# Rotary preparation beside the last feed-forward pairs, and gate sums laid out by block and broadcast in four parts

**Profiler page.** One profiled execution on the slowest core, in us unless ns is written; L12 is line 12 of the kernel. 1 busy time (PEld: TensorE's weight loads), 2 busy tenths in 40 slices (PEclk: granted clock), 3 DMA queues, 4 the chain that ended last, 5 costly groups with the idle time before them and its releaser, 6 DMA issues. The chain is left out here.

```text
span 1217.4 us, 19888 instructions
## 1 busy us (share of the span) xinstructions
PE 1020.5 (84%) x6123; PEld 595.3 (49%) x6123; DVE 958.1 (79%) x2438; ACT 651.9 (54%) x1083; POOL 512.7 (42%) x748
## 2 busy tenths in 40 slices
PE   6768989997888996575699999999999966688968
PEld 5356777754666875353322222222222234566756
DVE  5358999827999963896799999989999839878462
ACT  3534555523544553232437888987888941364443
POOL 1135544303555431356624455533537614603331
PEclk9979999998999998886559999999999987999979
DMA  6663322243333202000000000000011100000001
GB/s 177 149 186 114 107 70 70 73 135 104 104 108 100 70 1 65 0 1 1 0 1 19 1 18 19 19 35 19 18 52 53 36 24 1 1 1 1 1 1 36
DMA packets 53416, 60.53 MB, mean 50 GB/s; under 512 B 2091, under 2 KB 48083, under 8 KB 53333
## 3 DMA queue, kind: packets, MB, share of 16 engines
q1 hardware_dynamic: 53332, 59.51, 15.8%
HBM read 40.56 MB, written 18.94 MB: 49 GB/s over the span
## 5 line engine op out<-in xcount | busy, mean ns | idle before, releaser
L1950 DVE TENSOR_REDUCE BIG<-PS 128x1 f32<-128x512 f32 x512 | 319.3, 684 | 27.0 <-PE PS L991 25.5
L1447 ACT ACTIVATE MID<-PS 128x1024 f32<-128x1024 f32 x193 | 191.9, 1025 | 35.9 <-PE PS L1001 34.2
L2183 POOL TENSOR_TENSOR MID<-MID 128x256 f32<-128x256 f32 (+1 forms) x128 | 103.4, 810 | 239.8 <-ACT MID L1332 204.0
L991 PE MATMUL PS<-MID 64*128 64x512 bf16 x512 | 165.5, 404 | 6.8 <-DVE BIG L1950 2.7
L1329 ACT ACTIVATE MID<-BIG,GT 128x128 f32 (+13 forms) x112 | 81.1, 724 | 135.6 <-DVE MID L1745 135.1
L775 PE MATMUL PS<-BIG,XNT 128*128 (+4 forms) x384 | 150.9, 505 | 2.5 <-DVE BIG L1814 1.4
L804 PEld LDWEIGHTS PS<-BIG,MID 128*128 128x128 f32 x1152 | 141.9, 196 | 15.3 <-issue 8.4
L804 PE MATMUL PS<-BIG,MID 128*128 (+1 forms) x1152 | 144.9, 281 | 0.5 <-ACT MID L1346 0.3
L794 PE MATMUL PS<-CST,MID 128*128 128x128 f32 x576 | 89.6, 284 | 47.1 <-DVE MID L1777 46.2
L1001 PE MATMUL PS<-MID 64*128 64x512 bf16 x512 | 125.2, 386 | 2.8 <-ACT MID L1447 2.1
L991 PEld LDWEIGHTS PS<-MID 64*128 64x128 bf16 x512 | 38.3, 94 | 172.0 <-DVE BIG L1950 148.9
(11 more groups left out here) (303 smaller groups left out, 1943.7 us busy)
## 6 DMA issues: line engine op xcount, KB each, us to landing
skew<-MID SPq DMA_DIRECT2D x16, 1024.0 KB, 4.7
MID<-skew SPq DMA_DIRECT2D x16, 1024.0 KB, 5.5
BIG<-sums SPq DMA_DIRECT2D x2, 3584.0 KB, 28.2
MT<-in_L_ffn_up_weights SPq DMA_DIRECT2D x5, 512.0 KB, 3.9
NW<-in_L_ffn_down_weights SPq DMA_DIRECT2D x5, 512.0 KB, 3.7
NW<-in_L_ffn_up_weights SPq DMA_DIRECT2D x4, 512.0 KB, 3.6
MT<-in_L_ffn_down_weights SPq DMA_DIRECT2D x4, 512.0 KB, 3.5
skew<-CST SPq DMA_DIRECT2D x2, 512.0 KB, 4.4
```

The lines of the kernel that those rows point to most:

```text
L991: mm(d_bank(D_AT[e]), Q1T[u % 2][rows, h // 2, P * i:P * i + P], KT[u % 2][rows, h // 2, BANK * c:BANK * c + BANK], start=True, stop=True) ...
L1447: nc.scalar.activation(PSLOT[n % NP], slot, ACT.Exp).then_inc(a_left, 1)
L1950: nc.vector.reduce_max(MX[:, u % 2, i, h, c:c + 1], d_bank(n), AX.X).then_inc(d_left, 1)
L2183: ptt(E[:, k, c:c + w], E[:, k, c:c + w], WN[:, T % 2, bass.ds(h, 1), 256 - w:256].rearrange("p o s -> p (o s)"), ALU.mult).then_inc(ew_re ...
```

**Starting point.**

| what | value |
|---|---|
| time, median of 3 | 1220.67 us |
| the profiled execution's own time | 1219.19 us |
| its span in the trace | 1217.4 us |
| TensorE busy | 1020.5 us (84%) |
| VectorE busy | 958.1 us (79%) |
| ScalarE busy | 651.9 us (54%) |
| GpSimd busy | 512.7 us (42%) |
| mean granted TensorE clock | 0.923 |
| row maxima of block B on VectorE, 512 | 319.3 us, 684 ns each |
| broadcasts of `sums`, 3584 KB each | 28.2 us from issue to landing |
| stores of a distance row, 1024 KB each | 4.7 us from issue to landing |
| loads of a skewed row, 1024 KB each | 5.5 us from issue to landing |

**Task.**

```python
# block A: 8 heads of 128, gated causal attention, weights by distance level
g = -softplus(x @ Wg.T + bg);  G = cumsum(g, axis=1)          # gate sums, one per row and head
lam = softplus(x @ Wdl.T + Lparam)                            # 12 levels per row and head
A = (q k^T * scale) * exp(G[t] - G[s]) * lam[t, h, level(t - s)]   # for s <= t
out = layernorm((A @ v) @ Wo.T + x) * ln_g + ln_b
# feed-forward: blockwise fp4 rounding of x and of the hidden rows
h = silu(fp4_linear(x, w_gate)) * fp4_linear(x, w_up);  y = fp4_linear(h, w_down)
# block B: 16 heads of 8, rotary, softmax; keys are also the values
q, kv = rotary(x @ Wq) * 8 ** -0.5, rotary(x @ Wkv)
out = (softmax(q kv^T) @ kv) @ Wout + bout
# then: feed-forward, linear attention, butterfly MLP, distance attention, butterfly MLP
```

**Patch.** Block A: `sums` and `GB` are laid out by block of 128 columns, then by head; the broadcast is cut into four parts (blocks 0, 1, 2 to 3, 4 to 7). The distance row of tile 1 is made on VectorE between the two weight quantisations, and its store and load are put ahead of the two large parts.

Block B: the transposes of groups 0 and 1 and the projections of tiles 0 to 5 are issued around the last two feed-forward pairs, into the banks that gate and up products have left; tiles 0 to 3 are rotated ahead of the last residual, 4 and 5 ahead of the last normalisation. The split runs by groups of four heads: VectorE splits groups 0 and 1, GpSimd groups 2 and 3. The pads are written in three pieces, the addition of the output bias comes later on GpSimd, `rotate_and_split` takes two tiles in each of four steps instead of one in each of six after a first two, and `POOL_FACTORS` changes.

```diff
-POOL_FACTORS = {2: 1, 4: 1, 6: 1, 7: 1, 8: 1, 9: 1, 10: 1, 11: 1, 12: 1, 13: 2, 14: 3, 15: 3}
+POOL_FACTORS = {6: 1, 7: 2, 8: 2, 9: 2, 10: 2, 11: 2, 12: 2, 13: 2, 14: 1, 15: 1}
...
-        GB = BIG[:, 16384:24576].rearrange("p (h s) -> p h s", h=H)
+        GB = BIG[:, 16384:24576].rearrange("p (j h s) -> p j h s", j=NI, h=H)
-        GB_CHUNKS = [(0, 1), (1, NI)]
+        GB_CHUNKS = [(0, 1), (1, 2), (2, 4), (4, NI)]
...
             load_distances(0)
-            for chunk in range(1, len(GB_CHUNKS)):
+            store_distances(1)
+            sums_everywhere(0, 1)
+            load_distances(1)
+            for chunk in range(2, len(GB_CHUNKS)):
                 sums_everywhere(0, chunk)
-            for T in range(1, NT):
+            for T in range(2, NT):
                 store_distances(T)
                 load_distances(T)
...
+        def qk_bank(T):
+            return T % 4 if T < NI else (6, 7, 0, 1)[T % 4]
...
+                    if f == 0 and p == NT // 2 + 1:
+                        for T in (2, 3):
+                            project(T)
                     if p >= 2:
                         down(p - 2)
+                    if f == 0 and p == NT // 2:
+
+                        pe.wait_ge(h_ready, NT // 2)
+                        for g in range(2):
+                            ln_transposes(2, g, 2 + g, XN)
+                        for T in (0, 1):
+                            project(T)
...
+                for T in (4, 5):
+                    project(T)
+                ln_transposes(2, 2, 4, XN)
+                for T in range(6, NI + 4):
+                    project(T)
+                ln_transposes(2, 3, 5, XN)
+                for T in range(NI + 4, NT):
+                    project(T)
...
                         dve.wait_ge(ffw_load, 80)
                         for k in range(2):
                             quantise(0, "w", k)
+                            if k == 0:
+                                distance_row(1)
...
+                        elif f == 0:
+                            layer_norm_start(2, 3)
+                            for T in (4, 5):
+                                rotate(T)
+                            dve.wait_ge(rs_ready, rs_count(2, 3))
+                            dve.wait_ge(xn_ready[2], 3 * GROUP)
+                            norm_apply(2, 3)
...
                 for p in pending:
+                    if f == 0 and p == NT // 2 - 1:
+                        dve.wait_ge(b_load, 32 + 80)
+                        for T in range(4):
+                            rotate(T)
                     add_residual(p)
...
+                for T in (6, 7):
                     rotate(T)
...
+                def parts(g):
+
+                    n = 3 * g
+                    nc.vector.tensor_copy(stack_part(0, g), stack_source(g)).then_inc(part_done, 1)
+                    dve.wait_ge(part_done, n + 1)
+                    link(tt(stack_rest(), stack_source(g), stack_part(0, g), ALU.subtract))
+                    nc.vector.tensor_copy(stack_part(1, g), stack_rest()).then_inc(part_done, 1)
+                    dve.wait_ge(part_done, n + 2)
+                    link(tt(stack_rest(), stack_rest(), stack_part(1, g), ALU.subtract))
+                    nc.vector.tensor_copy(stack_part(2, g), stack_rest()).then_inc(part_done, 1)
+                    dve.wait_ge(part_done, n + 3)
+
+                parts(0)
                 for n, part in enumerate(KPART):
-                    last = nc.vector.tensor_copy(stack_dest(KST, 0, n), stack_piece(part, 1))
-                last.then_inc(parts_ready[0], 1)
+                    last = nc.vector.tensor_copy(stack_dest(KST, 0, n), stack_piece(part, 0, 1))
+                last.then_inc(parts_first, 1)
+                parts(1)
+                for q, (stack, of) in enumerate(((QST, QPART), (KST, KPART))):
+                    for n, part in enumerate(of):
+                        last = nc.vector.tensor_copy(stack_dest(stack, 1, n), stack_piece(part, 1, q))
+                last.then_inc(parts_second, 1)
...
+            def pads(tiles, heads):
+                nc.gpsimd.memset(QST[:, tiles, heads, MAXROW:SLOT], 0.0).then_inc(b_pad, 1)
+                nc.gpsimd.memset(KST[:, tiles, heads, MAXROW + 3:SLOT], 0.0).then_inc(b_pad, 1)
+                nc.gpsimd.memset(KST[:, tiles, heads, MAXROW:MAXROW + 3], 1.0).then_inc(b_pad, 1)
...
+                if f == 0:
+                    pool.wait_ge(values_done, 2 + NT * H)
+                    pads(slice(0, NI), slice(0, 2 * HG))
                 if stop > 2 * f + 2:
                     inverse_deviation(2 * f + 2, NG - 1)
...
+                pool.wait_ge(parts_second, 1)
+                nc.gpsimd.memset(VG[:, :, :, :, DH + 1:32], 0.0).then_inc(b_pad, 1)
...
+                def split_group(g):
+
+                    for q, (stack, of) in enumerate(((QST, QPART), (KST, KPART))):
+                        src = QK[:, 0:NI, D * q + HG * DH * g:D * q + HG * DH * (g + 1)].rearrange(
+                            "p t (h d) -> p t h d", h=HG)
+                        res = BWQ.rearrange("p (t h d) -> p t h d", t=NI, h=HG)
+                        for k in range(3):
+                            for n, part in enumerate(of):
+                                if part == k:
+                                    last = nc.gpsimd.tensor_copy(stack_dest(stack, g, n), src if k == 0 else res)
+                            if k < 2:
+                                link(last)
+                                link(ptt(res, src if k == 0 else res, stack_dest(stack, g, of.index(k)), ALU.subtract))
+                        link(last)
+                    pool.sem_inc(parts_pool, 1)
...
+                pads(slice(0, NI), slice(2 * HG, HB))
+                pool.wait_ge(qk_psum, NT)
+                pool.wait_ge(b_pad, 8)
+                split_group(2)
                 max_rows(0)
                 done = 0
                 for n in range(1, NU * NC):
-                    if n + NI + 1 < NT:
-                        rotate_and_split(n + NI + 1)
+                    if n == 1:
+                        split_group(3)
+                        pads(slice(NI, NT), slice(0, HB))
+                        pool.wait_ge(b_pad, 11)
+                        add_bias()
+                    if 2 <= n < 6:
+                        for T in range(NI + 2 * (n - 2), NI + 2 * (n - 1)):
+                            rotate_and_split(T)
```

More of the change, by code:

```diff
@@ L361, in build @@
         nm_ready = sem("nm_ready")
-        parts_ready = [sem("parts_ready0"), sem("parts_ready1")]
+        parts_first = sem("parts_first")
+        parts_second = sem("parts_second")
+        parts_pool = sem("parts_pool")
         vg_ready = sem("vg_ready")
@@ L374, in build, with stack_source, stack_rest, stack_part @@
         bo_psum = sem("bo_psum")
[L376 to L384, removed]
+        def stack_source(g):
+            heads = QK[:, 0:NI, :].rearrange("p t (q c) -> p t q c", q=2)
+            return heads[:, :, :, HG * DH * g:HG * DH * (g + 1)]
+        def stack_rest():
+            return REST[:, 0:2 * NI * HG * DH].rearrange("p (t q c) -> p t q c", t=NI, q=2)
+        def stack_part(part, g):
+            w = 2 * NI * HG * DH
+            return PT[part][:, w * g:w * g + w].rearrange("p (t q c) -> p t q c", t=NI, q=2)
+        def stack_piece(part, g, q):
+            return stack_part(part, g)[:, :, q].rearrange("p t (h d) -> p t h d", h=HG)
+        def stack_dest(stack, g, n):
+            return stack[:, 0:NI, HG * g:HG * g + HG, DH * n:DH * n + DH]
         def attn_plan():
@@ L598, in sums_everywhere @@
                 lo, hi = GB_CHUNKS[chunk]
-                rows = sums[:, NI * b + lo:NI * b + hi, :].rearrange("(o h) t p -> o h (t p)", o=1)
-                sp.dma_start(GB[:, :, P * lo:P * hi],
-                             rows.broadcast_to([P, H, P * (hi - lo)])).then_inc(gb_ready[chunk], 16)
+                rows = sums[NI * b + lo:NI * b + hi, :, :].rearrange("(o t) h p -> o (t h p)", o=1)
+                sp.dma_start(GB[:, lo:hi].rearrange("p j h s -> p (j h s)"),
+                             rows.broadcast_to([P, (hi - lo) * H * P])).then_inc(gb_ready[chunk], 16)
             def store_distances(T):
@@ L621, in _ @@
             sp.wait_ge(gr_ready, 1)
[L622 removed]
+            sp.dma_start(sums.rearrange("t h p -> (t h) p"), GR).then_inc(gr_stored, 16)
             sp.wait_ge(gr_stored, 16)
@@ L836, in _, with project @@
                     attend(b * NI + i)
+            def project(T):
+                pe.wait_ge(xt_ready[2], T // GROUP + 1)
+                if T == 0:
+                    pe.wait_ge(b_load, 32 + 80)
+                if T in (2, 3):
+                    pe.wait_ge(xt_ready[2], T - 1)
+                elif 4 <= T < NI:
+                    pe.wait_ge(qk_ready, T - 3)
+                elif T == NI:
+                    pe.wait_ge(x_ready[2], NT)
+                elif NI + 2 <= T < NI + 4:
```

(89 more changed lines are left out.)

14 lines of the change are left out of this document (4 added, 10 removed).

**Outcome.** Change in run time: -3.2%.

The kernel after takes 1180.47 us (median of four runs, 1177.73 to 1185.0) against 1220.33 us for the kernel before on the same chip: 39.9 us less, a ratio of 0.9678 with a 95% interval of 0.9647 to 0.9709. The forecast was 1188 us with a range of 1178 to 1201 us. The profiled execution of the kernel after was its longest (1185.0 us, span 1182.9 us), so its trace shows 34.5 us of difference, not 39.9.

The account below looks back on a forecast made before the run. The prediction took two stages to be bound by a serial start, each followed by long evenly paced loops: 1220.7 - 10 (block A) - 23 (block B) = about 1188 us, range 1178 to 1201 us.

Parts of the forecast that it names:

- 10 us (block A): Start of block A: with tile 1's row ahead, tile 2 starts at about 84 us instead of 94.14, gaining about 10 us.
- 23 us (block B): Passage into block B: first score-tile reduction at about 581 to 583 us instead of 605.57, gaining about 23 us.
- What is won is carried to the end: After both serial starts: gains were expected to last, since long evenly paced loops follow each.
- The row of tile 1 waits behind the broadcast; with it stored and loaded ahead, tile 1 starts at 66 to 70 us: Start of block A: the row waits behind 3584 KB; moved ahead, tile 1 starts at 66 to 70 us instead of 78.36.
- The load of row 1: Start of block A: this load was expected to share the DMA with 3 MB of broadcast.
- From the last residual about 20 us, first score tile at 581 to 583 us: Ahead of block B on VectorE: residual, statistics, rotations, normalisation and split take about 20 us from 561.
- The rotations fill the wait for the down product, which comes perhaps 0.5 us later: Ahead of block B: four rotations of about 1.4 us each fill VectorE's 5.99 us wait, delaying the product perhaps 0.5 us.
- A GpSimd memset slows the normalisation: Ahead of block B: VectorE's 6.51 us normalisation is slowed by a GpSimd memset; 1.2 us was expected after the change.
- The strongest way to end slower: GpSimd holds back the maxima: Block B: GpSimd delays maxima and later key stacks in several of 16 steps, giving about 1226 us; chance of slower 0.02.

**Why the prediction held, and where it was off.**

The forecast was 1188 us; 1180.47 us was measured, within the range, and faster as forecast. The sum of 10 us (block A) and 23 us (block B) was too small in both terms. With block A's part alone (the new layout of the gate sums, their broadcast in four parts, the early distance row of tile 1) the kernel took 13.2 us less than before, with block B's part alone 28.6 us less.

**The main cause.** Two serial passages became shorter, and what follows them kept its pace. The larger share, 28.6 us measured alone, comes from the passage into the rotary block: from the last feed-forward residual to the first score tile it took 45.2 us, and takes 16.3 us, as VectorE waits 10.2 us less, its work from SBUF is no longer held beside GpSimd's (8.1 us), its split is smaller (4.7 us), and four rotations run in a wait ahead of that residual (5.5 us). The rest, 13.2 us measured alone, comes from the start of block A, where GpSimd began tile 2 at 94.14 us and begins it at 80.92, most of it with the new layout of the gate sums, whose broadcast no longer starts with 512-byte pieces (39 GB/s). The two parts measured apart make 41.8 us, the whole 39.9 us.

**"What is won is carried to the end."** Right. The 512 row maxima take 351.3 us before and 351.6 us after, and tile 3 keeps the lead of tile 2 (111.38 us before, 98.08 after). The profiled execution of the kernel after loses about 5 us of block A's gain later in that block, which a kernel with the same block A does not do (last clamp at 444.4 instead of 448.6 us). The four timed runs of the kernel after lie 7 us apart, those of before 1.5 us.

**"The row of tile 1 waits behind the broadcast; with it stored and loaded ahead, tile 1 starts at 66 to 70 us."** The wait was read rightly in the main (the store of the row, issued at 63.32 us, took 9.3 us beside the broadcast, and 4.7 us in the new layout with the old order), its cure was not. This is the step that failed. The prediction gave the change of layout no price at all and took the broadcast to be as slow as before. With the old layout, but the new order and the four parts, tile 2 began at 101.05 us, 6.9 us later than before, and the kernel lost about 21 us of its 39.9. With the new layout and the four parts, but the old order, it lost only 4.4 us, and tile 1 began at 70.64 us instead of 78.36. Of the 11.3 us by which the whole change beats block B's part alone, the early row so brings about 4 and the layout with its four parts about 7. That the 10 us put on the order came near the 13.2 us measured was luck in part.

In the new layout a partition receives 4 to 16 KB in one piece; in the old one, pieces of 512 bytes to 2 KB in the four parts, and before the change 512 bytes for the first block and 3584 for the rest. From 39 to 51 us, with the first part under way, the DMA moved 264 GB/s in the new layout and 38 to 39 GB/s in the old one, cut or not; the pieces of 3584 bytes, and the rows beside them, then went at 304 GB/s. So by the windows the slow part is the one of 512-byte pieces, and cutting the old layout in four made a second one. The early row with the old, uncut broadcast was not run. The load of row 1 was not held up as feared: tile 1 began at 64.98 us, without waiting for it. The Trainium skill, "DMA: Bandwidth & Descriptors", section "Why small descriptors are slow (HBM only)", gives a fixed overhead of about 3 cycles for a packet that takes a cycle per 32 bytes. An estimate from that figure is 3 cycles in 19 for 512 bytes. The direction agrees with these runs, the size does not: a factor of nearly 7 in rate was measured, so that overhead is not the main part here.

**"From the last residual about 20 us, first score tile at 581 to 583 us."** The parts were right except the split, which was put at 11.5 us for two groups of heads and takes 8.2 us. Residual and statistics, two rotations, normalisation and two more rotations were put at 8.5 us and take 7.9. In the trace the first score tile comes at 569.10 us, counted with the 7.5 us by which the last residual already lies ahead. The term of 23 us for block B was 28.6 us by the run with that part alone; the split accounts for 3.3 us of what was missing, and the rest is not taken apart.

**"The rotations fill the wait for the down product, which comes perhaps 0.5 us later."** Right in kind. With all rotations put back behind the normalisation the kernel took 1188.18 us, 7.7 us more (29.8 us less than the kernel before beside it, where the whole change has 39.9), and the stretch from the residual before the last to the first score tile grew by 6.2 us. The last residual was delayed by 1.7 us, not 0.5.

**"A GpSimd memset slows the normalisation."** Right, and wider than that. In the kernel before the slowest normalisation instruction took 3.49 us, beside a memset of 3.51 us. With GpSimd's pads and bias put back beside VectorE's work, the pads now in smaller memsets, the kernel took 1188.09 us, 7.6 us more, but the four normalisations took only 1.49 us (1.11 in the kernel after, 6.51 before). There one subtraction took 4.87 us instead of 0.69 beside a GpSimd addition of 4.57 us. The Trainium skill, "GPSIMD Engine Reference", section "Key points", states that GpSimd shares its SBUF interfaces with VectorE and that they contend when a VectorE instruction has two SBUF inputs or runs in a mode with two ports. The subtraction has two SBUF inputs, and beside the addition the trace agrees. Beside memsets it does not: there an addition of two SBUF tensors kept its 0.42 us, while casts and the normalisation, with one tensor input, were slowed; no row shows in which mode these ran.

**"The strongest way to end slower: GpSimd holds back the maxima."** It did not happen. A split group was put at 8 us and took 7.8 us, and behind it GpSimd still waited 11.19 us for the first maxima, and 132.9 us in the whole stage.

The remaining part of block B's 28.6 us was not run apart: the smaller split on VectorE (12.9 to 8.2 us), TensorE's transposes beside it (a wait of 5.05 us down to 0.17), and the first projections, for which VectorE waited 3.24 us before and waits no more. By the two traces these are 12.8 us; with the 6.2 us of the early rotations and the 6.6 us by which GpSimd's pads and bias lengthened the stretch it makes 25.6 of 28.9 us. That is arithmetic on rows, not a measurement.

**What to carry to other kernels.**

Look at the shape of a broadcast before its place in the queue. Laid out so that each partition receives one piece of 4 KB or more, it stopped holding up the small transfers behind it; cutting the old layout into small pieces to reorder them gained 19.1 us where leaving it alone gained 28.6. At a passage between two stages list the waits of the engine that has the next serial work, and fill them with work whose inputs are already there, at the cost of a small delay of what it waited for. Keep long GpSimd instructions away from a stretch in which VectorE works from SBUF on the critical path, or give them to a stretch where it reads PSUM, as the row maxima do.

**What the hardware showed that was not expected.**

- A broadcast of 512 KB in pieces of 512 bytes ran at 38 to 39 GB/s with the DMA engines 35 to 46% busy, in the kernel before as well; pieces of 3584 bytes ran at 304 GB/s with them 98% busy, and pieces of 4 KB and more at 264 GB/s, both with transfers of rows among them. The skewed row loads of 1024 KB go in pieces of 1 KB (256 floats) and land in 5.4 us. Whether the length of the pieces or their distance in DRAM makes the slow ones slow was left open.
- SyncE was held for 6.89 us at a 512 KB transfer and for 3.18 us at a store of a row, each issued while an earlier part of 512-byte pieces was under way. With nothing of the kind ahead the same 512 KB shape took 0.38 us to issue. The number of pieces alone does not explain it.
- A VectorE instruction that is held beside one of GpSimd's is held for about the rest of the other's duration: 4.87 us beside 4.57 us, 3.49 us beside 3.51 us. It depends on the pair: beside memsets casts and normalisations were held, additions of two SBUF tensors were not; beside a GpSimd addition these were. The pads, cut into memsets of 0.39 to 1.83 us, cost VectorE 1.1 us (0.4 at the normalisation, 0.7 at a cast) where the uncut ones cost the normalisation 5.4.
- It works the other way too: in the kernel before two GpSimd copies of 128x256 took 3.86 us beside VectorE's split, and the same two take 0.74 us in the kernel after, beside the row maxima.
